# Adding pairs of quads on GpSimd before TensorE sums them, in the dilated attention

**Profiler page.** How to read it: one execution, slowest core, us unless ns; L and a number is a source line. 1 busy time by engine, 2 the same in 40 slices (tenths; PEclk the granted TensorE clock), 3 DMA queues, 4 the chain that set the end, 5 groups by cost and what they waited for, 6 DMA issues and landing times. The chain is left out here.

```text
span 5535.2 us, 99650 instructions
## 1 busy us (share of the span) xinstructions
PE 4201.7 (76%) x31045; PEld 2976.9 (54%) x31045; DVE 3540.1 (64%) x11340; ACT 2192.7 (40%) x5283; POOL 2356.6 (43%) x2960
## 2 busy tenths in 40 slices
PE   9588788788887881388885779777999999993460
PEld 8355555555555551244443469654666666662460
DVE  3666666666666665577774743477888888885332
ACT  1366666666666661255553546431111111110120
POOL 2232332333333221122220766664666666675547
PEclk9788988988889895588887889898999999995685
DMA  6322222222222220322224222222000000003332
GB/s 194 75 65 63 61 65 67 62 64 69 60 65 63 59 52 21 90 66 57 63 59 130 88 67 71 64 76 53 5 5 4 5 5 4 5 5 97 92 111 77
DMA packets 506465, 333.07 MB, mean 60 GB/s; under 512 B 263041, under 2 KB 465233, under 8 KB 503393
## 3 DMA queue, kind: packets, MB, share of 16 engines
q1 hardware_dynamic: 483489, 284.71, 20.0%
q0 software_dynamic: 20224, 41.00, 2.6%
q10 hardware_dynamic: 2240, 1.05, 0.1%
HBM read 208.37 MB, written 116.52 MB: 59 GB/s over the span
## 5 line engine op out<-in xcount | busy, mean ns | idle before, releaser
L594 DVE TENSOR_REDUCE vit_Mx<-vit_ps 128x2 f32<-128x394 f32 x1024 | 568.4, 567 | 456.5 <-PE vit_ps L350 420.1
L1713 PE MATMUL dil_ps<-dil_AT,dil_spread 128*128 128x274 f32 (+9 forms) x2496 | 704.7, 394 | 46.1 <-DVE dil_AV L1876 42.9
L518 POOL CAST vit_parts<-vit_qk 128x197 bf16<-128x197 f32 x256 | 82.1, 351 | 1264.3 <-ACTq L472 1224.3
L1775 POOL TENSOR_TENSOR dil_AV<-dil_AV 128x548 f32<-128x548 f32 (+8 forms) x288 | 402.2, 1397 | 459.3 <-DVE dil_AV L1876 454.8
L480 ACT ACTIVATE vit_PR<-vit_ps 128x394 f32<-128x394 f32 x1024 | 485.2, 498 | 269.6 <-PE vit_ps L363 231.6
L1713 PEld LDWEIGHTS dil_ps<-dil_AT,dil_spread 128*128 128x128 f32 x2496 | 425.6, 191 | 251.0 <-issue 133.1
L1876 DVE TENSOR_TENSOR dil_AV<-dil_ps,dil_vpad 128x274 f32<-128x274 f32 (+9 forms) x1248 | 473.9, 410 | 118.0 <-PE dil_ps L1713 103.3
L1844 DVE TENSOR_TENSOR dil_PR<-dil_q,dil_kpad 128x1096 f32<-128x1096 f32 (+5 forms) x416 | 459.9, 1125 | 3.5 <-ACT dil_kpad L1742 3.1
L350 PE MATMUL vit_ps<-vit_KS,vit_QS 96*128 96x197 bf16 x2048 | 368.7, 265 | 55.6 <-DVE vit_Mx L594 39.4
L594 DVE TENSOR_REDUCE att_Mx<-att_ps 128x1 f32<-128x274 f32 x768 | 314.4, 439 | 125.6 <-PE att_ps L350 99.7
L363 PE MATMUL vit_ps<-vit_QS,vit_KS 99*128 99x197 bf16 x2048 | 365.7, 265 | 28.5 <-PE vit_ps L397 9.4
(11 more groups left out here) (324 smaller groups left out, 9524.0 us busy)
## 6 DMA issues: line engine op xcount, KB each, us to landing
vit_scr<-vit_parts SPq DMA_DIRECT2D x128, 295.5 KB, 2.5
vit_QS<-vit_scr SPq DMA_DIRECT2D x768, 49.2 KB, 2.4
vit_KS<-vit_scr SPq DMA_DIRECT2D x768, 49.2 KB, 2.4
emb_XI<-in_x SPq DMA_DIRECT2D x16, 1182.0 KB, 8.5
att_scr<-att_parts SPq DMA_DIRECT2D x32, 411.0 KB, 2.8
att_QS<-att_scr SPq DMA_DIRECT2D x192, 68.5 KB, 2.7
att_KS<-att_scr SPq DMA_DIRECT2D x192, 68.5 KB, 3.1
moe_xs<-moe_zs SPq DMA_DIRECT2D x152, 64.0 KB, 1.8
```

Of the source, the lines that this page charges most:

```text
L594: e.tensor_reduce(Mx[:, g, ts[0]:ts[-1] + 1, h], SB[b][:, 0:JW].rearrange("p (t k) -> p t k", k=T), AX.X, ALU.max).then_inc(sfree[b], 1)
L1713: e.matmul(BB[j % BBS][:, c:T], spread[:, FOUR * gr + slot, :], AT[:, g % 2, s, c:T], start=True, stop=True).then_inc(b_ready, 1)
L1775: e.tensor_tensor(pairs[:, :, 0, c:T], pairs[:, :, 0, c:T], pairs[:, :, 1, c:T], ALU.add)\
```

**Timings so far.**

| what | value |
|---|---|
| time, median of 3 runs (lowest to highest) | 5527.72 us (5526.61 to 5533.45) |
| the profiled execution's own time | 5537.36 us |
| its span in the profile | 5535.2 us |
| TensorE matmul busy, of the span | 4201.7 us (76%) |
| VectorE busy | 3540.1 us (64%) |
| GpSimd busy | 2356.6 us (43%) |

**Computes.**

```python
qkv = x @ W_qkv + b_qkv
...
pos = jnp.arange(Nx)
j = pos[None, :] - deltas[:, None]
valid = j >= 0
jc = jnp.maximum(j, 0)
kg = k[:, :, jc]
vg = v[:, :, jc]
...
attn = jax.nn.softmax(scores, axis=2)
out = jnp.einsum('bhon,bhond->bhnd', attn, vg)
...
return out_flat * gate @ W_out + b_out
```

**Modification.** GpSimd, after the second quad of each two, adds that quad's sum to the first one's, in the first one's slot. TensorE adds one such pair at a time: five identity matmuls an image instead of ten. `AV` holds six quads instead of five, and the places of the sums, of the gating, of the output projection and of the q, k, v projections in the order of the engines move back by one to three offsets. VectorE waits for pairs that have been taken instead of quads.

```diff
-    BBS, AVS, PRS, RING = 3, 5, 4, 3
+    BBS, AVS, PRS, RING = 3, 6, 4, 3
...
         def pe_events(g):
             now = [(4, ("sum", g, 0)), (11, ("spread", g, 0))]
-            now += [(FOUR * x + 14, ("add", g, x)) for x in range(QUADS)]
-            now += [(NO + 14, ("proj", g, 0))]
+            now += [(FOUR * x + 15, ("add", g, x)) for x in range(1, QUADS, 2)]
+            now += [(NO + 17, ("proj", g, 0))]
...
-                now += [(8, ("yT", g + 2, 0))] + [(17 + 2 * x, ("qkv", g + 2, x)) for x in range(4)]
+                now += [(8, ("yT", g + 2, 0))] + [(20 + 2 * x, ("qkv", g + 2, x)) for x in range(4)]
...
         def dve_events(g):
-            now = [(5, ("rec", g, 0)), (NO + 10, ("gated", g, 0)), (NO + 14, ("proj", g, 0))]
+            now = [(5, ("rec", g, 0)), (NO + 13, ("gated", g, 0)), (NO + 17, ("proj", g, 0))]
...
                 def add_up(g, quad):
-                    e.wait_ge(quad_ready, g * QUADS + quad + 1)
+                    quad -= 1
+                    e.wait_ge(quad_ready, (g * QUADS + quad) // 2 + 1)
...
-                             start=(quad == 0), stop=(quad == QUADS - 1),
+                             start=(quad == 0), stop=(quad == QUADS - 2),
...
-                        e.tensor_tensor(av[:, 0, c:T], av[:, 0, c:T], av[:, 2, c:T], ALU.add).then_inc(quad_ready, 1)
+                        ins = e.tensor_tensor(av[:, 0, c:T], av[:, 0, c:T], av[:, 2, c:T], ALU.add)
+                        ins.then_inc(pair_ready, 1)
+                        if i // FOUR % 2 == 1:
+                            e.wait_ge(pair_ready, quad + 1)
+                            first = AV[:, (quad - 1) % AVS, 0, c:T]
+                            e.tensor_tensor(first, first, av[:, 0, c:T], ALU.add).then_inc(quad_ready, 1)
...
-                            e.wait_ge(av_used, quad - AVS + 1)
+                            e.wait_ge(av_used, (quad - AVS) // 2 + 1)
...
-                        e.wait_ge(av_used, (g + 1) * QUADS)
+                        e.wait_ge(av_used, (g + 1) * QUADS // 2)
```

More of the change, by code:

```diff
@@ L1519, in dilated_phase @@
         half_ready = signal("half_ready")
+        pair_ready = signal("pair_ready")
         quad_ready = signal("quad_ready")
```

**Outcome.** Change in run time: +0.5%.

| what | before | after |
|---|---|---|
| time, median of 6 runs (lowest to highest) | 5528.30 us (5526.61 to 5533.45) | 5556.71 us (5556.20 to 5557.85) |
| ratio, 95% interval | | 1.005 (1.0037 to 1.0063) |
| span in the profile | 5535.2 us | 5554.9 us |
| TensorE matmul busy | 4201.7 us | 4174.2 us |
| VectorE busy | 3540.1 us | 3557.0 us |

The change makes the kernel 0.5% slower, 28 us, where 22 us less were forecast. TensorE has 160 matmuls less to do, and the stage still takes longer. The profiled execution before was a long one (5537.36 us), so the two traces differ by 19.7 us of the 28.

A forecast was written before the change was run, and what follows sets the result against it. The prediction took VectorE as the limit in the first part of each dilated-attention image and TensorE in the second. Terms: 1.0 + 0.2 - 0.5 = 0.7 us an image, 22 us in all, giving 5506 us, range 5475 to 5536.

The forecast's parts named there:

- Two of the five sums leave the part where TensorE is the limit, 1.0 us an image, the others give 0.2: Dilated attention: two matmuls leave the second part (products 250 wide and narrower), 1.0 us; three leave the first, 0.2 us.
- The reading behind the 0.2: First part of an image (270-wide products, score products): VectorE has no idle time and is the limit; TensorE has slack.
- GpSimd's own time does not reach the end: GpSimd is 65% busy and sums are taken several products later, so five additions of 0.72 us each do not delay the end.
- The additions stall VectorE for a quarter of their time, 0.5 us an image: First part of an image: three new GpSimd additions block VectorE for a quarter of 0.72 us each, 0.5 us lost.
- The way to the other side: First part: three additions stall VectorE in full, 2.1 us; stage loses 0.9 us an image, about 5557 us; slower 0.20.
- The sixth buffer is worth nothing: Sixth buffer for the quads: only keeps the pairs from making VectorE wait; given nothing in the sum.

**Why the prediction was wrong.**

The forecast was 5506 us, and 0.60 for faster; the kernel took 28 us longer than before. **The main cause is the clock of TensorE.** GpSimd's additions hold up VectorE's normalisation of a later image (three short instructions, 1.27 us before, mostly 2.76 us after). TensorE, which waited 1.0 us for it, then waits 1.7 to 2.5 us, and in 16 of 21 images its clock falls from 2.4 to 1.2 GHz for some microseconds. With six idle matmuls put into that wait, and no other instruction changed, the clock stayed up and the kernel went from 1.005 to 0.9999 of the time before. That kernel leaves one sum out of each image's total, so it shows the cause and is not a version to use.

By mean images (those without inverse deviations): 36.95 us before; 35.94 with the five sums gone and no additions on GpSimd (-1.0); 36.88 with the additions and the clock held up (+0.9, the six matmuls included); 38.22 with the clock falling (+1.3). The 5 images of the changed kernel that kept their clock took 36.96 us, which agrees with the third.

- "Two of the five sums leave the part where TensorE is the limit, 1.0 us an image, the others give 0.2": right in size as a sum, 1.0 us measured against 1.2, in the kernel without the additions (which leaves every second quad out of the total). How it divides between the parts is not shown. The reading behind the 0.2, that VectorE never idles in the first part, looked at the 270-wide products alone: over the same 13 images the 274- and 266-wide ones waited 8.3 and 3.9 us.
- "GpSimd's own time does not reach the end": right as far as the sums go; in these images TensorE had no wait for a pair.
- "The additions stall VectorE for a quarter of their time, 0.5 us an image": this step failed first. It was worked out from the score products, which as a whole got faster (192.0 to 183.9 us over 500 us). The instructions that lost are those of the normalisation, 475 to 871 ns each: three of GpSimd's instructions now follow each other without a gap beside them, and all three of VectorE's are held up where one was. The collisions cost 0.9 us an image. The Trainium skill, "SBUF — State Buffer", section "Who interferes with whom", says that a VectorE instruction in a two-port mode and a GpSimd instruction shut each other out of a shared port pair for the whole instruction of whichever issued first, and that `tensor_scalar`, which the normalisation is, can be in such a mode. The trace does not show the mode; that the normalisation ended 0.08 us after GpSimd's third instruction agrees with the lock.
- The sum had no term for the clock, and this is what turned the sign: +1.3 us an image. The prediction looked at no wait of TensorE. In the image shown, a wait grew from 1.0 to 2.4 us, and then 6.6 us of work ran at a granted clock of 0.52. The trace of the kernel before held the warning: in one image of four TensorE waited 2.8 to 2.9 us, and after the wait shown above, of 2.94 us, the next 6.3 us ran at a granted clock of 0.50.
- The way to the other side, "all three additions stall VectorE in full, 5557 us", hit the number by chance: its stall of 2.1 us an image did not happen, 0.9 us of it did, and the clock made up the rest.
- "The sixth buffer is worth nothing" was not tried by itself.

With the normalisation moved to where no score products stand, in both kernels, the same change takes 27.4 us off (5539.60 to 5512.20 us), 1.2 us in an image without inverse deviations. There the normalisation takes 2.11 us with and without the change, and the clock stays at 1.00. That is the saving of 1.2 us that was forecast, without the stall of 0.5: the saving was sized well, the price was not. That 27.4 lies near the 22 us forecast is in part chance.

**What to carry to other kernels.**

When work moves to GpSimd, list the VectorE instructions near it that work from SBUF to SBUF, short ones too, and ask which engine starves while they wait. A wait of TensorE is not priced by its length alone: look at the granted clock in the windows behind the waits that are already there, and ask whether a longer one will bring it down. Where a wait can't be removed, a few idle matmuls inside it may be cheaper than the clock; that they can be added here with every sum kept is not shown.

**What the runs showed of the hardware.**

Waits of nearly the same length ended differently: after 2.38 us in one image the clock fell (39.63 us, 0.91), and the image just before it, with a wait of 2.39 us, kept 1.00 (37.09 us); why is open. In the images without inverse deviations, waits of 1.0 us (kernel before) and 1.48 us (no additions on GpSimd) were followed by the lower clock in none of 21, waits of 1.7 to 2.5 us (kernel after) in 16 of 21. Six matmuls that do nothing, 1.50 us an image, made the kernel 0.5% faster.

Beside GpSimd's additions, three normalisation instructions of VectorE took 892, 894 and 1130 ns, against 333 for one that was not held up. VectorE's products that read one operand from PSUM were not slower beside more work on GpSimd: 427 ns before and after at 270 columns, 413 and 411 at 250.
